# A graph-network block on one core: low weight parts on TensorE and ScalarE, transposes a slot later, first masks on VectorE

**Profiler page.** The page is one execution under the profiler, slowest core; times in us unless marked ns, Lnnn a source line. Parts: engine busy times, 40 slices in busy tenths (PEclk is TensorE's granted clock), DMA queues, the critical chain, the costliest instruction groups (busy, mean ns, idle before and its releaser), DMA issues.

```text
span 565.2 us, 8843 instructions
## 1 busy us (share of the span) xinstructions
PE 488.0 (86%) x3042; PEld 449.5 (80%) x3042; DVE 469.5 (83%) x904; ACT 347.7 (62%) x944; POOL 250.4 (44%) x253
## 2 busy tenths in 40 slices
PE   0027977989999998977999999999999999999991
PEld 0026867889999998977888888888888888888991
DVE  4979979898999999898999998989989889792220
ACT  1934584767778685675848757568576795743330
POOL 2454634444362727375175472771743705102021
PEclk9998997989999999998999999999999999999997
DMA  2954333535351625545146442461451515001010
GB/s 99 278 159 133 124 130 96 178 105 181 99 209 50 222 80 183 203 159 186 58 161 212 137 146 107 166 214 24 178 198 50 156 63 169 23 1 37 1 39 18
DMA packets 18837, 71.13 MB, mean 126 GB/s; under 512 B 4571, under 2 KB 5755, under 8 KB 18776
## 3 DMA queue, kind: packets, MB, share of 16 engines
q0 software_dynamic: 15408, 65.72, 35.1%
q1 hardware_dynamic: 3378, 4.79, 2.9%
HBM read 64.09 MB, written 6.85 MB: 126 GB/s over the span
## 4 chain that ended last, share of the span: by engine, by line
PE 58%; DVE 18%; DMA 7%; ACT 7%; issue 6%; POOL 3%; DVEq 0%; POOLq 0%; ACTq 0%
PE l1ps L579 23%; PE l1ps L583 11%; PE yps L599 11%; DVE work L809 10%; DMA work<-in_edge_attr,idx 6%; PE yps L603 6%; PE tps L560 3%; PE l1ps L588 3%; ACT work L423 2%; ACT cat L394 2%; POOL work L324 2%; DVE work L798 1%; POOL out_y L338 1%; DVE cat L809 1%; DVE inl L898 1%
## 5 line engine op out<-in xcount | busy, mean ns | idle before, releaser
L324 POOL DMA_INDIRECT work<-in_edge_attr,idx x98 | 118.8, 1213 | 197.4 <-DVE cat L809 148.8
L809 DVE TENSOR_TENSOR work<-work 128x768 f32<-128x768 f32 (+14 forms) x174 | 151.4, 902 | 1.0
L432 ACT ACTIVATE hff<-l1ps,b1e 128x512 f32<-128x512 f32 (+2 forms) x120 | 72.6, 605 | 111.1 <-PE l1ps L588 105.3
L423 ACT ACTIVATE work<-work,mk 128x96 f32<-128x96 f32 x427 | 120.3, 367 | 21.8 <-DMA work<-in_edge_attr,idx 21.7
L579 PE MATMUL l1ps<-inh,w1h 128*128 128x512 f32 (+2 forms) x480 | 118.3, 370 | 1.7 <-ACT hh L434 1.0
L579 PE MATMUL l1ps<-inh,w1l 128*128 128x512 f32 (+2 forms) x480 | 113.7, 360 | 0.0
L583 PE MATMUL l1ps<-inl,w1h 128*128 128x512 f32 (+2 forms) x480 | 112.4, 357 | 0.0
L894 DVE TENSOR_TENSOR hl<-hff,hh 128x512 fp32r<-128x512 f32 (+2 forms) x120 | 71.3, 594 | 39.1 <-ACT hh L434 33.5
L338 POOL DMA_INDIRECT out_y<-xr,oidx x49 | 68.5, 1398 | 76.9 <-DVE xr L925 62.9
L599 PE MATMUL yps<-w2h,hh 128*128 128x256 f32 x392 | 98.6, 282 | 0.0
L599 PE MATMUL yps<-w2l,hh 128*128 128x256 f32 x392 | 98.0, 280 | 0.0
(11 more groups left out here) (138 smaller groups left out, 462.3 us busy)
## 6 DMA issues: line engine op xcount, KB each, us to landing
work<-in_L_gnn_W SPq DMA_DIRECT2D x2, 1024.0 KB, 6.3
work<-in_edge_attr,idx POOLq DMA_INDIRECT x98, 5.3
xr<-in_L_gnn_W SPq DMA_DIRECT2D x1, 1024.0 KB, 11.0
xr<-in_x,nid POOLq DMA_INDIRECT x49, 4.1
out_y<-xr,oidx POOLq DMA_INDIRECT x49, 3.2
work<-in_dst SPq DMA_DIRECT2D x1, 415.0 KB
dstp<-in_dst SPq DMA_DIRECT2D x1, 415.0 KB
hff<-in_L_gnn_W SPq DMA_DIRECT2D x3, 128.0 KB, 7.5
```

The costliest lines, as they stand in the source:

```text
L324: pool.indirect_dma_start(out=ell[g % 2][:, at:at + kk * F], out_offset=None, in_=edge, in_offset=bass.IndirectOffsetOnAxis(ap=idx[:, a + ...
L423: last = act.activation(es[g % 2][:, at * F:(at + 1) * F], ell[g % 2][:, src:src + F], ACT.Copy, scale=mk[:, a + j, e:e + 1])
L432: act.activation(hf[C % 2][:, 0:cols], l1ps[C % 2][:, 0:cols], ACT.Relu, bias=b1e[:, m:m + 1])
L809: return V.tensor_tensor(out=slots(buf, n, per, 0, size // 2) if out_ is None else out_, in0=slots(buf, n, per, 0, size // 2), in1=slots(b ...
```

**Starting point.**

| what | value |
|---|---|
| median time (lowest to highest) | 566.95 us (566.94 to 568.34) |
| the profiled execution: time, span | 566.98 us, 565.2 us |
| PE busy | 488.0 us (86%) |
| DVE busy | 469.5 us (83%) |
| ACT busy | 347.7 us (62%) |
| POOL busy | 250.4 us (44%) |
| TensorE's waits for ACT at the transposes after 90 us | 14.7 us in 10 waits |
| chain that ended last: PE, DVE, DMA, ACT | 58%, 18%, 7%, 7% |

**Computes.**

```python
h    = max(layernorm(x), 0)
sum_ = segment_sum(edge_attr, dst);  cnt = segment_sum(1, dst)
max_ = where(cnt > 0, segment_max(edge_attr, dst), 0)
mean = sum_ / max(cnt, 1)
z    = concat([h, sum_, max_, mean, u[0]])          # 256 + 3*96 + 64
out  = x + (relu(z @ W1 + b1) @ W2 + b2) + h
```

**Change tried.** TensorE makes each low part of the weights (other than W1's first half, which stays with GpSimd) as `ident @ raw - ident @ high` in PSUM, and ScalarE copies it out. VectorE's three subtractions are dropped, and its bias, mask and late-mask operations move ahead of the first `in_low`. The flag's matmul moves behind six low parts, the bias matmuls behind all ten. The warm-up has 52 matmuls instead of 26. The first group's masks are all made by VectorE. Transposes are in slots 3, 4, 6, 7 instead of 2, 3, 5, 6; the first slot of each batch does layer 2 ahead of layer 1; the evacuations move with them, and the last tile's `in_low` stands after the next `tree_head`.

```diff
-    WARM = 26
+    WARM = 52
+    LOWS = [(raw1[1][:, c, a:a + 4 * P], w1h[:, 2 + c, a:a + 4 * P], w1l[:, 2 + c, a:a + 4 * P], slice(0, P), 1) for c in range(2) for a in (0, 4 * P)]
+    LOWS += [(raw1r[0:3 * KR, a:a + 4 * P], w1r[:, a:a + 4 * P], w1r[KR:2 * KR, a:a + 4 * P], slice(KR, 2 * KR), 2) for a in (0, 4 * P)]
+    LOWS += [(raw2[:, c:c + 2, :], w2h[:, c:c + 2, :], w2l[:, c:c + 2, :], slice(0, P), 3) for c in range(0, HC, 2)]
+    W1_LOWS = 4
+    def low_bank(i):
+        return (l1ps[0], l1ps[1], yps[1], yps[2])[i % 4]
     def trans_at(b, k):
-        return HC - 1 if b == 1 else (2, 3, 5, 6)[k]
+        return HC - 1 if b == 1 else (3, 4, 6, 7)[k]
...
 # GpSimd
-                        pool.wait_ge(w_lo, 3)
+                        pool.wait_ge(low_ps, len(LOWS))
...
-                        pool.wait_ge(w_lo, 1)
+                        pool.wait_ge(low_ps, W1_LOWS)
...
 # ScalarE
+            act.wait_ge(ident_ready, 1)
+            act.activation(negid[:, :], ident[:, :], ACT.Copy, scale=-1.0).then_inc(ident_ready, 1)
...
             act.activation(warm[:, 1:2], pid[:, :], ACT.Sqrt)
+            for i, (_, _, low, rows, _) in enumerate(LOWS):
+                act.wait_ge(low_ps, i + 1)
+                ps = low_bank(i)[rows, :]
+                act.activation(low, ps if len(low.shape) == 2 else ps.rearrange("p (c d) -> p c d", d=D), ACT.Copy).then_inc(low_out, 1)
...
-            mask(0, 0, 2)
             root(0)
...
-                        if n:
-                            means(gs[0])
-                    if m == 3:
+                    if m == 3 and n:
+                        means(gs[0])
+                    if m == 4:
                         in_high(b, 0)
...
-                    if m == 4:
+                    if m == 5:
                         in_high(b, 1)
-                    if m == 5 and len(gs) > 1:
+                    if m == 6 and len(gs) > 1:
                         means(gs[1])
-                    if m == 6:
+                    if m == 7:
                         in_high(b, 2)
+                    relu(s * HC + m)
                     if m == 7:
                         in_high(b, 3)
-                    relu(s * HC + m)
...
 # TensorE
+            pe.wait_ge(ident_ready, 2)
+            def lows(i):
+                raw, high, _, rows, ready = LOWS[i]
+                n = raw.shape[0]
+                pe.wait_ge(w_hi, ready)
+                if i >= 4:
+                    pe.wait_ge(low_out, i - 3)
+                pe.matmul(low_bank(i)[0:n, :], ident[0:n, 0:n], raw, start=True, stop=False)
+                pe.matmul(low_bank(i)[0:n, :], negid[0:n, 0:n], high, start=False, stop=True).then_inc(low_ps, 1)
+            for i in range(W1_LOWS + 2):
+                lows(i)
+            pe.wait_ge(bad_ready, 1)
+            pe.matmul(yps[3][0:1, 0:2], ones_f[:, :], bad[:, :], start=True, stop=True).then_inc(bad_ps, 1)
+            for i in range(W1_LOWS + 2, len(LOWS)):
+                lows(i)
             pe.wait_ge(c_in, 64)
             for m in range(HC):
                 last = pe.matmul(yps[0][:, m:m + 1], w1u[:, ks(m)], u0[:, :], start=True, stop=True)
             last.then_inc(bias_ps, 1)
-            pe.wait_ge(bad_ready, 1)
-            pe.matmul(yps[3][0:1, 0:2], ones_f[:, :], bad[:, :], start=True, stop=True).then_inc(bad_ps, 1)
...
+            pe.wait_ge(low_out, len(LOWS))
             transposes(0, 0)
             transposes(0, 1)
...
-                if C == HC:
+                if C and m == 0:
                     layer2(C - 2)
                 layer1(C)
-                if C >= 2 and C != HC:
+                if C >= 2 and m:
                     layer2(C - 2)
...
 # VectorE
                 if g == 0:
-                    at = (k1 + k2 + k1) * F
                     dve.wait_ge(ell_in[0], ell_count(0))
-                    V.tensor_tensor(out=s[:, k2 * F:2 * k2 * F].rearrange("p (e f) -> p e f", f=F), in0=e[:, at:at + k2 * F].rearrange("p (e f) -> p e f", f=F),
-                                    in1=mk[:, a + 1, 0:k2, None].broadcast_to([P, k2, F]), op=ALU.mult).then_inc(dve_step, 1)
+                    V.tensor_tensor(out=s[:, 0:n * k2 * F].rearrange("p (n e f) -> p n e f", n=n, f=F),
+                                    in0=e[:, 0:n * (k1 + k2) * F].rearrange("p (n e f) -> p n e f", n=n, f=F)[:, :, k1:k1 + k2, :],
+                                    in1=mk[:, a:a + n, 0:k2, None].broadcast_to([P, n, k2, F]), op=ALU.mult).then_inc(dve_step, 1)
...
-            dve.wait_ge(w_hi, 1)
-            V.tensor_tensor(out=w1l[:, 2:4, :], in0=raw1[1], in1=w1h[:, 2:4, :], op=ALU.subtract).then_inc(w_lo, 1)
+            dve.wait_ge(bias_ps, 1)
+            V.tensor_tensor(out=b1e[:, :], in0=yps[0][:, 0:HC], in1=b1c[:, :], op=ALU.add).then_inc(bias_set, 1)
+            dve.wait_ge(mb_step, 2)
+            V.tensor_tensor(out=mk[:, 0:MASKED, :], in0=mk[:, 0:MASKED, :], in1=mb[:, :, :], op=ALU.mult).then_inc(mb_step, 1)
+            overlap(late).then_inc(mask_ready, 1)
             in_low(0, 0)
             in_low(0, 1)
-            dve.wait_ge(w_hi, 2)
-            V.tensor_tensor(out=w1r[KR:2 * KR, :], in0=raw1r[KR:2 * KR, :], in1=w1r[KR:2 * KR, :], op=ALU.subtract).then_inc(w_lo, 1)
-            dve.wait_ge(mb_step, 2)
-            V.tensor_tensor(out=mk[:, 0:MASKED, :], in0=mk[:, 0:MASKED, :], in1=mb[:, :, :], op=ALU.mult).then_inc(mb_step, 1)
-            dve.wait_ge(bias_ps, 1)
-            V.tensor_tensor(out=b1e[:, :], in0=yps[0][:, 0:HC], in1=b1c[:, :], op=ALU.add).then_inc(bias_set, 1)
-            dve.wait_ge(w_hi, 3)
-            V.tensor_tensor(out=w2l[:, :, :], in0=raw2, in1=w2h[:, :, :], op=ALU.subtract).then_inc(w_lo, 1)
-            overlap(late).then_inc(mask_ready, 1)
             moments(1)
...
             lo(6)
+            lo(7)
             in_low(1, 0)
             in_low(1, 1)
             moments(2)
             residual(1)
+            lo(8)
             scales(2)
             tree_head(2)
             for s in range(1, NB + 1):
...
-                    if s * HC + m - 1 < NCH:
+                    if m == 0:
+                        in_low(s, 3)
+                    if HC < s * HC + m - 1 < NCH:
                         lo(s * HC + m - 1)
...
-                    if m == 3:
+                    if m == 4:
                         in_low(b, 0)
...
-                    if m == 4:
+                    if m == 5:
                         in_low(b, 1)
...
-                    if m == 6:
+                    if m == 7:
                         in_low(b, 2)
-                    if m == 7:
-                        in_low(b, 3)
                         if s + 2 < NB:
                             scales(s + 2)
                             tree_head(g_of[s + 2][0])
```

More of the change, by code:

```diff
@@ L154, in gnn_block @@
     warm = sbuf("warm", [P, 2])
+    negid = sbuf("negid", [P, P], f32r)
     pid, lim, basep = sbuf("pid", [P, 1]), sbuf("lim", [P, 1]), sbuf("basep", [P, 1])
@@ L188, in gnn_block @@
     thr_ready, act_counts, dve_counts = S("thr_ready"), S("act_counts"), S("dve_counts")
-    w_hi, w_lo, w_pool, bias_ps, bias_set = S("w_hi"), S("w_lo"), S("w_pool"), S("bias_ps"), S("bias_set")
-    e_step, warm_up = S("e_step"), S("warm_up")
+    w_hi, w_pool, bias_ps, bias_set = S("w_hi"), S("w_pool"), S("bias_ps"), S("bias_set")
+    e_step, warm_up, ident_ready, low_ps, low_out = (S(n) for n in ("e_step", "warm_up", "ident_ready", "low_ps", "low_out"))
     idx_ready, mask_ready, bad_ready, bad_ps, bad_step, flag_ready = (S(n) for n in
@@ L267, in _ @@
             with sp.If(general > 0):
+                sp.wait_ge(bias_ps, 1)
                 for p, gout in enumerate((gsum, gmax)):
@@ L411, in mask @@
                 a, n, k1, k2, _, _ = groups[g]
-                if g == 0:
-                    act.wait_ge(mask_ready, 1)
                 if g == 1 and piece == 0:
                     act.wait_ge(bias_ps, 1)
-                if g == 2:
-                    act.wait_ge(mask_ready, 2)
+                if g <= 2:
+                    act.wait_ge(mask_ready, g)
                 if piece == 0:
@@ L423, in mask @@
                     last = act.activation(es[g % 2][:, at * F:(at + 1) * F], ell[g % 2][:, src:src + F], ACT.Copy, scale=mk[:, a + j, e:e + 1])
-                if piece == pieces - 1 or g == 0:
+                if piece == pieces - 1:
                     last.then_inc(masked, 1)
@@ L541, in _ @@
             for r in range(SPR):
-                last = pe.matmul(l1ps[0][:, 0:1], gcmp[:, r, :], ones_b[:, :], start=(r == 0), stop=(r == SPR - 1))
+                last = pe.matmul(tps[:, 0:1], gcmp[:, r, :], ones_b[:, :], start=(r == 0), stop=(r == SPR - 1))
             last.then_inc(counted, 1)
+            pe.wait_ge(ident_ready, 2)
[13 more added lines that the diff above has]
+                lows(i)
             pe.wait_ge(c_in, 64)
@@ L576, in layer1 @@
                     for c in range(KC):
-                        if C == 0 and wt is w1l and c == 2:
```

(44 more changed lines are left out.)

**After the run.** The edit saved 0.53% of the run time.

| | before | after |
|---|---|---|
| median time, 12 runs each | 567.27 us | 564.52 us |
| lowest to highest | 565.6 to 568.42 us | 561.17 to 566.65 us |
| ratio, 95% interval | | 0.9947, 0.9931 to 0.9964 |
| the profiled execution: time, span | 566.98, 565.2 us | 563.38, 561.4 us |

The change made the kernel 0.53% (3.0 us) faster. The forecast was 558.5 us, 8.5 us faster. "Before" and "after" are the kernel without and with the change.

What follows compares the result with a forecast made beforehand. The prediction took VectorE to cost time before about 260 us and TensorE to be busy without a gap after, carrying only a head start. Gains of 4 + 1 + 3.5 = 8.5 us gave 558.5 us, range 553 to 565 us.

Steps and rivals of the forecast that it cites:

- the step on batch 1: Batch 1: chunk 7's low part no longer waits behind a tree head (4.18 us of TensorE idle); 1 us gain.
- the middle: From 208 to 267 us: transposes one slot later absorb TensorE's lag once, VectorE's own work stops the rest; 3.5 us gain.
- the start: Start: VectorE about 4.5 us earlier at batch 1, TensorE warm, ScalarE's masks and TensorE's work holding the gain to 4 us.
- The first masks on VectorE: Start: the VectorE masks give nothing, as the flag's matmul behind six low parts may come 1 us later.
- The other side: Slower end, about 571 us: low-part matmuls at half clock, flag 3 us late, TensorE waiting about 0.7 us at batch borders.

**Why the prediction was wrong.**

The forecast had the right sign, and its sum of 8.5 us was nearly three times the 3.0 us measured. Its main miss is the step on batch 1, which took a cost for a gain. That step and the middle together were to bring 4.5 us and brought 0.2, and the start 1.2 us less than forecast.

**The main cause of the measured gain is the new start.** With the start alone (low parts of the weights on TensorE and ScalarE, warm-up, masks, moved bias) and the old slots, the kernel was 2.8 us faster than before (ratio 0.9951, 0.9936 to 0.9966; the medians differ by 2.2 us). With the slots and their orders alone it was 1.3 us faster (0.9977). With both, but the low part of chunk 8 back behind the tree head of batch 2, it was 5.2 us faster. So, by differences: the start 2.8, the slots without that low part 2.4, and that low part minus 2.2 us, in sum 3.0. Each of these carries about a microsecond of uncertainty, and the slots' 2.4 us is a difference taken on top of the new start.

**The start, 4 us forecast, 2.8 measured.** The forecast took VectorE to be about 4.5 us earlier at batch 1, TensorE to be warm, and ScalarE's masks and TensorE's own work to hold the gain to 4 us. VectorE was 5.6 us earlier at the statistics of batch 1 (54.30 against 59.88 us). It then waited 1.70 us for ScalarE's masks at the next tree head, and TensorE was 3.0 us earlier from the second chunk on. The parts of the mechanism were seen, and the term was 1.2 us too large; part of that was lost later, as the start alone had TensorE 3.2 us earlier in batch 0 and 2.0 us from batch 8 on. TensorE ran at a granted clock of 1.00, the 2.4 GHz level, from 55 to 60 us, where before it had 0.50, the 1.2 GHz level, until 58.5 us. Layer 1 of the first chunk took 1.6 us instead of 2.9. The low parts of the weights had kept TensorE busy from 27.28 us on, with 0.5 us of idle time before the flag's matmul, and the bias matmuls and the warm-up followed them. Its pace had doubled by the third low part, at 31.46 us. Whether the longer warm-up was needed to hold it, and how the 2.8 us divide between VectorE's lighter start and the faster TensorE, no run parted. The Trainium skill's "TensorE: Matmul & The Clock Gate", section "What's actually happening", states that activity moves this clock between just two levels, half and full; the trace agrees, as stretches of even work read 0.50 or 1.00, and the 0.73 of 57 to 60 us before spans a change from one to the other.

**The first masks on VectorE, nothing forecast.** The tree head behind them came 0.23 us earlier; VectorE reached them only at 39.03 us, 1.5 us after the flag was made. The flag's matmul, thought to come perhaps 1 us late behind six low parts, ran at 36.52 us as before (36.54): from 31.46 us on the low parts took about 1.1 us each.

**Batch 1, 1 us of gain forecast, and the step that failed.** The forecast reasoned that the low part of chunk 7 no longer waits behind a tree head, that this takes away a TensorE wait of 4.18 us, and that 1 us of it would be kept. It read one moved line and not the one beside it. The low part of chunk 8 was moved ahead of the same tree head, and needs a `relu` that ScalarE does after masks that wait for a gather. VectorE stood 1.81 us, the tree head came at 82.07 instead of 82.86 us, so that there 0.8 us of the head start of 3.0 were left, and TensorE waited 4.67 us for the low part of chunk 9, which VectorE made behind the trees. Putting this one line back made the kernel 2.2 us faster than the change: 562.1 us, a ratio to before of 0.9908 (0.9895 to 0.9922) instead of 0.9947 (0.9931 to 0.9964). The tree head then came at 80.46 us and TensorE's wait was 2.81 us.

**The middle, 3.5 us forecast.** The forecast held that transposes one slot later absorb TensorE's idle time of 9.6 us between 208 and 267 us once, up to what VectorE's own work allows. It took a slot for 3.3 us; before, a batch of eight slots took 31.3 us there, 3.9 us a slot. With the low part of chunk 8 put back, the slots brought 2.4 us over the start alone, and that for batch 1 and the middle together, where the forecast had 4.5. TensorE's idle time from 100 to 267 us hardly fell, from 14.6 to 14.2 us. It changed its name: the wait for ScalarE's means of the tree at the transposes became one for VectorE's low part of the tile transposed before (9.4 us in 5 waits), and ScalarE's waits for gathers rose from 12.9 to 23.6 us. None of the names that were tried was the limit. With that low part made ahead of the tree the wait moved back to the means and the kernel took the time of the change (ratio 0.9946); without 6.4 us of VectorE's additions of b2 in batches 2 to 7 (a kernel whose output lacks b2 there) the ratio was 0.9951; with the stores issued behind the gathers, 0.9959; with ScalarE's masks for the next batch's first trees a slot later up to batch 5, 0.9976, and with these masks and without b2, 0.9965, all beside the change's 0.9947. In all of these TensorE waited 13.1 to 15.2 us in that stretch. The sentence "VectorE's own work stops the rest" did not hold up: with 8.5 us less of VectorE's work in the stretch TensorE waited as long. What limits it was not shown. A candidate that remains is the ring of tree, gather issue by GpSimd, landing, mask and next tree; a run with smaller gathers, which would test it, was not made.

**The other side, 571 us.** Its conditions, low parts at half clock throughout and waits at each batch's border, did not come true: the first two low parts took 2.27 and 1.91 us and the next ones about 1.1, and VectorE's waits at the border cost TensorE nothing after 300 us, where it was busy for 100.00 us of the next 100. That the order behind the second one can cost much was seen with all of ScalarE's masks for the next batch's first trees made a slot later: the kernel took 602.3 us, as VectorE waited 34.4 us for masks at its tree heads and TensorE 24.0 us for the last tile's low part behind them.

**What to carry to other kernels.**

When a line is moved ahead of a long block on an in-order engine, ask what that line itself waits for, through the order of the engine that feeds it: here one small subtraction cost 2.2 us, more than two thirds of what the whole change brought. A consumer put a slot later gains slack only if its producers' order around it doesn't move as well, and a wait that changes its name while its sum stays is a symptom; take work or waits away in turn before believing any one name. Where an engine is full to the end, a head start that reaches that stage is kept: with the start alone the lead was 3.2 us in batch 0, 2.0 us at batch 8, and 2.0 us at batch 14.

**What the runs showed of the hardware.**

- A low part of the weights on TensorE (a 128x512 f32 matmul by the identity and one of fp32r) takes 1.09 us from start to start from the third on (31.46 to 32.55 us); the first took 2.27 us (27.28 to 29.55 us), the second 1.91 us.
- The row of the granted clock reads 1.00 from 43 to 49 us before, while 26 matmuls of 128x256 take 0.22 us each there; after, 52 of them take 0.125 us each under the same reading. In these traces the row does not tell the pace ahead of its first change, and the durations do.
- After a wait of 3.61 us TensorE goes on at the lower level: the four transposes at 251.23 us take 1.08 us, at a granted clock of 0.50 from 251.0 to 252.1 us, and the four at 243.56 us, which followed other matmuls, took 0.60 us at 1.00.
- The spread between executions was 2.8 us before and 5.5 us after, in 12 runs each.
